# Attention over 112 passes and a tile-by-tile mixing stage: maxima turned as bf16 parts, one-hot codes in six slices, and the mixing stage as one pipelined run

## The chip, the cores and the metric

The kernel runs on one core of a Trainium2 chip. The core has five engines that work side by side and hand over through semaphores: TensorE (PE, matrix multiplications), VectorE (DVE), ScalarE (ACT), GpSimd (POOL) and SyncE (SP), which here only starts transfers (DMA). The metric is the device time of one execution in microseconds, the median of several runs.

## The reference

Two layers over 2 images of 56 x 56 tokens with 256 channels.

```python
# layer 0: attention in 8 heads of 32 channels, keys and values from x padded by reflection
energy = einsum('bhdq,bhdk->bhqk', q, k);  attn = softmax(energy)
x = gamma * einsum('bhdk,bhqk->bhdq', v, attn) + x
# layer 1: t = tokens of x, shape (2, 3136, 256)
n = layernorm(t)                              # no scale, no offset
Q, K, V = n @ Wq.T + bq, n @ Wk.T + bk, n @ Wv.T + bv
scores = einsum('sbf,tbf->bst', Q, K) / 16    # "s" is the image, "b" the place: 2 x 2 scores per place
t = t + einsum('bst,tbf->sbf', softmax(scores), V)
# graph attention over 1,048,576 edges gives each token 4 expert scores; the best 2 of 4 experts are mixed
h = layernorm(t) @ W_gat;  a_src, a_dst = (h * att_src).sum(-1), (h * att_dst).sum(-1)
t = t + sum_e gate_e * (gelu(layernorm(t) @ W1[e] + b1[e]) @ W2[e] + b2[e])
```

## The kernel before

It is five functions that `build` calls one after another: `prepare`, `attend`, `mix`, `general`, `route`. Each has one instruction stream per engine, written out in order by hand, with explicit semaphore waits; at the end of a function all engines meet before the next one starts. A stream is executed strictly in its written order.

**attend** makes layer 0 in 112 passes (`NIT`: 2 images, 8 heads, 7 chunks of 448 queries). A pass n runs over 7 groups i: PE makes scores of 4 key tiles (`scores`, L715), subtracts each query's maximum in the same accumulation (L718, operands `minus` and `mrows`), ACT takes the exponential (`exps`, L635), PE multiplies by the values (`values`, L743). The maxima of pass n+2 are made ahead: PE makes rough bf16 scores ("leads", `leading`, L674) into two PSUM buffers, DVE takes the maximum over each (`maxima`, L914). A lead may start only when the maximum of the lead two before it is read. Passes with an even chunk two ahead have 28 leads, the others 21; each group issues up to two leads, then values, then the other leads, then values and the next scores. `max_of_parts` (L923) joins the maxima of a pass, and at group 4 (`ROWS`) `max_rows` (L682, L688) turns them into a row over all partitions with f32 multiplications by an identity, ACT copies the row as bf16 (`high_part`, L625), and DVE subtracts that from the f32 row in three of four partitions of each group (`max_parts`, L931), so that `mrows` holds the high and the low bf16 part.

Into the same passes other work is woven: at group 1 DVE adds the counts of edge targets (`add_counts`) and writes the one-hot codes of the next pass (`one_hots`: L809, 128 x 2128, and L811, 128 x 1064), which PE multiplies in 19 matmuls at group 0 (`count_targets`, L728). At group 2 PE folds the output of the pass before (`fold_heads`, L697), DVE adds it at group 3 (`add_head`). Passes 0 to 14 and 34 to 49 also hold sorting work on DVE (`edge_work`).

**mix** makes layer 1's attention and the graph's node rows: DVE takes means and variances of all 56 tiles of 112 tokens (`moments`), ACT a square root, DVE the reciprocal; then a loop over 28 places n (a tile of each image) with POOL normalising (L1081), PE transposing (L1153), ACT copying (L1114), PE making queries and keys (L1161) and values (L1167), DVE adding the biases (L1219, L1222), the four dots (L1228), softmax and the weighted sum into `xtok` (L1247). PE waits in a step for the ACT copy of the tile, and POOL waits for PE. Then moments again, and a second loop over 56 tiles: normalise, transpose, two ACT copies (L1126, L1127), the small product with `Wgat` (L1182), DVE copy (L1259). At the end DVE makes `att` products, and SP writes the node rows to memory (L1065).

**general** holds a path taken only on an overflow flag; here it writes neutral states and reads them back. **route** first loads the expert weights with SP (`w1` L1578, `w2` L1579, `b1` L1580, `b2` L1582, `bg` L1585), all counted by `w_in`, on whose full count PE, ACT and DVE wait. Then PE runs the experts over 14 chunks of tokens (L1663, L1674), while POOL gathers node rows (L1608).

Of the kernel before, what the change touches and what calls it, by code (L numbers as in the profile page):

```python
# [17 lines left out]
F32 = mybir.dt.float32  # L18
# [68 lines left out]
def build(nc, a, out):  # L87
    ctx = ExitStack()
    with ctx:
# [29 lines left out]
        mix(nc, a, s, xtok, xhT, nodes)  # L119
        states = ctx.enter_context(nc.sbuf_tensor("states", [QT, TILES, SW], F32))  # L120
        general(nc, a, s, e, states)
        route(nc, a, s, e, xtok, xhT, nodes, states, out)
# [321 lines left out]
def attend(nc, a, s, e, xtok):  # L444
# [6 lines left out]
    with ctx:  # L451
# [24 lines left out]
        high = sb("high", [P, CH], BF16)  # L476
        mrows = sb("mrows", [P, 2, CH], BF16)
        minus = sb("minus", [P, P], BF16)
        lower = sb("lower", [P, 1], F32)
# [37 lines left out]
        high_ok = sem("high_ok")  # L517
# [20 lines left out]
        COUNT, FOLD, ROWS = 0, 2, 4  # L538
        SORT, SPLIT, SWAP, TAKE, LISTS, DONE = 0, 1, 15, 34, 35, 49
# [76 lines left out]
        def _(act):  # L616
# [29 lines left out]
            high_part(0)  # L646
            for n in range(NIT):
                for i in range(GROUPS):
# [4 lines left out]
                    if i == ROWS and n + 1 < NIT:  # L653
                        high_part(n + 1)
# [3 lines left out]
        def _(pe):  # L658
# [18 lines left out]
            def max_rows(m):  # L677

                pe.wait_ge(mx_ok, m + 1)
                par, odd, at = m % 2, m % NCH % 2, 0  # L680
                if odd:
                    pe.matmul(ps_m[:, 0:P // 2], mx[:, 1 - par, 3:4].broadcast_to([P, P]), identf[:, P // 2:P],  # L682
                              start=True, stop=True)
                    at = P // 2
                for t in range(LT[odd]):
                    w = min(P, CH - at)
                    r = P // 2 if (m % NCH == NCH - 1 and t == 3) else P
                    ins = pe.matmul(ps_m[:, at:at + w], mx[0:r, par, t:t + 1].broadcast_to([r, P]), identf[0:r, 0:w],  # L688
                                    start=True, stop=True)
# [94 lines left out]
        def _(dve):  # L784
# [5 lines left out]
            dve.memset(lower[:], -1.0).then_inc(init, 1)  # L790
            dve.wait_ge(init, 6)
            for g in range(4):
                dve.memset(minus[g * HD:g * HD + 2], -1.0)
                ins = dve.memset(lower[g * HD:g * HD + 1], 0.0)
            ins.then_inc(init, 3)
            dve.wait_ge(const, 5)
            dve.wait_ge(init, 9)
# [6 lines left out]
            def one_hots(n):  # L804

                at = slice(n * HC, (n + 1) * HC)
                if n >= 2:
                    dve.wait_ge(hist, n - 1)
                dve.tensor_tensor(onehot[:, n % 2, :, 0:QT], e["row"][:, at].unsqueeze(2).broadcast_to([P, HC, QT]),  # L809
                                  lanes[:].unsqueeze(1).broadcast_to([P, HC, QT]), ALU.is_equal)  # L810
                dve.tensor_tensor(onehot[:, n % 2, :, QT:QT + TILES], e["col"][:, at].unsqueeze(2).broadcast_to([P, HC, TILES]),  # L811
                                  lanes[:, 0:TILES].unsqueeze(1).broadcast_to([P, HC, TILES]), ALU.is_equal)\
                    .then_inc(hot_ok, 1)
# [103 lines left out]
            def max_of_parts(m):  # L917

                dve.wait_ge(lead_max, leads_before(m + 1))
                if m:  # L920
                    dve.wait_ge(mrow, m)
                t = LT[m % NCH % 2]
# [26 lines left out]
            one_hots(0)  # L949
            maxima(0, range(LT[0] * NCH))  # L950
            max_of_parts(0)
            max_parts(0)
            maxima(1, range(LT[1] * NCH))
            max_of_parts(1)
            dve.wait_ge(gamma_in, 16)
# [933 lines left out]
```

## Time and profile before

| | us |
|---|---|
| median of 3 runs (lowest to highest) | 5218.48 (5215.85 to 5221.14) |
| the profiled execution | 5212.77 |
| its span | 5211.0 |
| PE busy | 4489.2 (86%) |
| DVE busy | 3351.5 (64%) |
| ACT busy | 1765.3 (34%) |
| POOL busy | 556.5 (11%) |

The span is that of one execution; "busy" is the sum over an engine's instructions, and PE's ends are modelled. By time, `prepare` takes up to 404 us, `attend` up to 3871, `mix` up to 4403, `general` with the loads of `route` up to 4444, and the experts the rest. PEclk in the rows is TensorE's granted clock as a share of 2.4 GHz; its two levels are 1.2 and 2.4 GHz, so 0.50 is the lower and 1.00 the upper.

### The profile page before, as it was taken

What the parts mean: (1) busy time and instruction counts of PE and PEld (TensorE: products, weight loads), DVE (VectorE), ACT (ScalarE), POOL (GpSimd) and SP (SyncE); (2) the same over time, 40 slices, a digit from 0 to 9 for tenths busy, and PEclk for the clock granted to TensorE, in tenths of its full rate; (3) what the DMA queues carried; (4) which work ended last, traced back from release to release, by engine and by line L of the source; (5) the groups of instructions that cost most, each with busy time, mean ns of one, the idle gap of its engine ahead of it and who ended that gap; (6) DMA issues with size and microseconds to landing.
All of it is one profiled execution on the core that took longest, in us unless ns stands there. A gap on an engine that the chain in (4) does not pass through costs nothing. (4 is left out here: it accounts for less than half of the span.)

```text
span 5211.0 us, 65285 instructions
## 1 busy us (share of the span) xinstructions
PE 4489.2 (86%) x24854; PEld 1830.3 (35%) x24854; DVE 3351.5 (64%) x7417; ACT 1765.3 (34%) x2393; POOL 556.5 (11%) x572
## 2 busy tenths in 40 slices
PE   3546999999999999999999999999976655699999
PEld 1321222333322223333333333333323323466666
DVE  6886777666677666666666666666645551566664
ACT  2321333344433333443343444433431112233332
POOL 5330000000000000000000000000001002777200
PEclk7776999999999999999999999999987765899999
DMA  5323010210101101011011010110000001312000
GB/s 147 118 81 88 1 32 1 39 32 1 32 4 28 32 1 32 1 32 32 1 32 32 1 32 1 32 32 1 1 10 0 0 0 28 35 16 20 10 11 11
DMA packets 109325, 135.38 MB, mean 26 GB/s; under 512 B 49976, under 2 KB 93448, under 8 KB 106984
## 3 DMA queue, kind: packets, MB, share of 16 engines
q1 hardware_dynamic: 98248, 127.78, 9.7%
q0 software_dynamic: 10784, 3.63, 1.5%
q8 instruction: 191, 3.13, 0.3%
q14 instruction: 102, 0.84, 0.1%
HBM read 90.83 MB, written 40.53 MB: 25 GB/s over the span
## 5 line engine op out<-in xcount | busy, mean ns | idle before, releaser
L914 DVE TENSOR_REDUCE part<-ps_a 128x1 f32<-128x448 f32 x2800 | 1624.7, 619 | 1078.9 <-PE ps_a L674 1072.3
L635 ACT ACTIVATE prob<-ps_s 128x896 f32<-128x896 f32 x1344 | 1171.0, 915 | 1778.2 <-PE ps_s L718 1778.2
L743 PE MATMUL ps_o<-prob,vv 128*33 128x448 f32 (+1 forms) x5600 | 1409.4, 559 | 0.0
L674 PE MATMUL ps_a<-ka,qa 128*128 128x448 bf16 x2800 | 864.7, 367 | 192.4 <-DVE part L914 158.2
L715 PE MATMUL ps_s<-qf,kf 32*128 32x448 f32 (+1 forms) x5600 | 820.8, 599 | 1.9 <-ACT prob L635 1.9
L674 PEld LDWEIGHTS ps_a<-ka,qa 128*128 128x128 bf16 x2800 | 216.4, 99 | 1087.3 <-DVE part L914 645.1
L715 PEld LDWEIGHTS ps_s<-qf,kf 32*128 32x128 f32 (+1 forms) x5600 | 235.5, 185 | 528.1 <-issue 417.1
L1674 PE MATMUL ps_y<-we,hid 128*112 128x256 f32 x1792 | 395.6, 380 | 23.5 <-DVE xtok L1702 23.5
L1663 PE MATMUL ps_h<-xhT,we 128*128 128x448 f32 x896 | 348.2, 544 | 62.0 <-DMA bg<-in_ln_beta 54.4
L743 PEld LDWEIGHTS ps_o<-prob,vv 128*33 128x33 f32 (+1 forms) x5600 | 222.1, 109 | 460.5 <-issue 425.0
L1071 POOL MEMSET ident<- 128x128 f32 x1 | 0.2, 204 | 3468.9 <-POOLq L451 3468.9
L1674 PEld LDWEIGHTS ps_y<-we,hid 128*112 128x112 f32 x1792 | 318.4, 178 | 106.9 <-issue 40.0
L1608 POOL DMA_INDIRECT rows<-node_rows,rare_index x336 | 329.9, 982 | 100.5 <-issue 99.7
L718 PE MATMUL ps_s<-mrows,minus 32*128 32x448 bf16 (+1 forms) x2800 | 289.9, 353 | 0.0
L1161 PE MATMUL ps_qk<-wT,xnT 128*112 128x512 f32 x224 | 163.9, 899 | 122.1 <-ACT xnT L1114 122.1
L809 DVE TENSOR_TENSOR onehot<-target_row,lanes 128x2128 bf16<-128x2128 bf16 x112 | 265.1, 2367 | 1.0 <-POOL floor_c L612 1.0
L1623 ACT ACTIVATE hid<-ps_h,be 128x448 f32<-128x448 f32 x224 | 141.6, 633 | 350.9 <-PE ps_h L1663 350.8
L1663 PEld LDWEIGHTS ps_h<-xhT,we 128*128 128x128 f32 x896 | 171.7, 192 | 218.6 <-issue 152.4
L335 PE MATMUL p_p<-xT,w 128*128 128x448 f32 x224 | 109.5, 636 | 125.3 <-ACT full L298 119.0
L1702 DVE SCALAR_TENSOR_TENSOR xtok<-ps_y,gate,xtok 112x256 f32<-112x256 f32 x224 | 92.9, 477 | 186.9 <-PE ps_y L1674 184.0
L811 DVE TENSOR_TENSOR onehot<-target_col,lanes 128x1064 bf16<-128x1064 bf16 x112 | 140.9, 1258 | 0.0
L718 PEld LDWEIGHTS ps_s<-mrows,minus 32*128 32x128 bf16 (+1 forms) x2800 | 88.8, 95 | 147.8 <-issue 147.8
(228 smaller groups left out, 3263.5 us busy)
## 6 DMA issues: line engine op xcount, KB each, us to landing
qf<-q_full SPq DMA_DIRECT2D x64, 392.0 KB, 10.3
qa<-q_parts SPq DMA_DIRECT2D x64, 196.0 KB, 3.8
ka<-k_parts SPq DMA_DIRECT2D x64, 196.0 KB, 5.6
raw<-in_edge SPq DMA_DIRECT2D x8, 1024.0 KB, 5.6
v_rows<-vrow SPq DMA_DIRECT2D x2, 3300.0 KB, 10.0
vv<-v_rows SPq DMA_DIRECT2D x16, 412.5 KB, 12.0
xtok<-in_x SPq DMA_DIRECT2D x2, 3136.0 KB, 22.3
q_full<-full SPq DMA_DIRECT2D x28, 224.0 KB, 2.3
```

The costliest lines, as they stand in the source:

```text
L635: act.activation(prob[:, (n + i) % 2, at, :], ps_s[:, at, 0:CH], ACT.Exp).then_inc(prob_ok, 1)
L674: pe.matmul(ps_a[g % 2][0:w, 0:CH], qa[:, slot, q * P:q * P + w], ka[:, slot, kc * CH:(kc + 1) * CH], start=True, stop=True).then_inc(lead, 1)
L715: pe.matmul(ps_s[0:w, g, 0:CH], kf[r, slot, i * P:i * P + w], qf[r, slot, qs], start=True, stop=False)
L718: ins = pe.matmul(ps_s[0:w, g, 0:CH], minus[r, 0:w], mrows[r, n % 2, :], start=False, stop=True)
L743: ins = pe.matmul(ps_o[o:o + VW, 0:CH], vv[0:r, slot, kt], prob[0:r, (n + i) % 2, g, :], start=(i == 0 and h == 0), stop=(i == KG) if half ...
L809: dve.tensor_tensor(onehot[:, n % 2, :, 0:QT], e["row"][:, at].unsqueeze(2).broadcast_to([P, HC, QT]), lanes[:].unsqueeze(1).broadcast_to( ...
L914: dve.tensor_reduce(part[0:w, m % 2, t, kc:kc + 1], ps_a[g % 2][0:w, 0:CH], AX.X, ALU.max)\
L1161: ins = pe.matmul(ps_qk[img][0:QT, 0:2 * C], xnT[:, par, img * 2 + h], wT[:, h, 0:2].rearrange("p i n -> p (i n)"), start=(h == 0), stop=( ...
L1608: pool.indirect_dma_start(rows[:, c % RB, k - c * CC, :], None, s["node"], bass.IndirectOffsetOnAxis(ap=e["index"][:, k:k + 1].bitcast(U32 ...
L1623: act.activation(hid[:, e % 2, f], ps_h[j % 2][:, 0, 0:CH], ACT.Gelu, bias=b1[:, e, f:f + 1])\
L1663: ins = pe.matmul(ps_h[j % 2][:, 0, 0:CH], w1[:, e, h, f * P:(f + 1) * P], xhT[:, h, c * CH:(c + 1) * CH], start=(h == 0), stop=(h == 1))
L1674: ins = pe.matmul(ps_y[e % 2][0:QT, q // 2, (q % 2) * C:(q % 2 + 1) * C], hid[:, e % 2, f, q * QT:(q + 1) * QT], w2[:, e, f], start=(f == ...
```

## The change

In `attend` the maxima are split into bf16 parts before they are turned. `split_max` (DVE, after `max_of_parts`) writes the high part and the remainder into `mparts`, each maximum widened to 64 pairs, and the turn multiplies `mparts` by a bf16 identity, so that even partitions get the high part and odd ones the remainder; ACT then copies the row straight into `mrows` (`take_rows`), and `high_part` and `max_parts` are gone. `one_hots` is cut into six slices of a quarter (rows) or a half (columns) of the codes, one after each pair of maxima in groups 2, 3 and 4. `mix` becomes one unrolled run over 28 + 3 steps. POOL makes the scales (with a power of -0.5), ACT normalises both times, the second normalisation, turn and product with `Wgat` of a tile follow two and three steps behind its attention, biases are added by PE as a bf16 product with a row of ones (three parts), only the keys are copied out of PSUM, and the node rows leave in two groups. `w1` is loaded in `mix` and kept (`experts`).

```diff
-            def high_part(m):
+            def take_rows(m):
                 act.wait_ge(mrow, m + 1)
-                if m:
-                    act.wait_ge(mrow_ok, m)
-                act.activation(high[:], ps_m[:, 0:CH], ACT.Copy).then_inc(high_ok, 1)
+                if m >= 2:
+                    act.wait_ge(score, (m - 1) * HALVES)
+                act.activation(mrows[:, m % 2, :], ps_m[:, 0:CH], ACT.Copy).then_inc(mrow_ok, 1)
...
-                    ins = pe.matmul(ps_m[:, at:at + w], mx[0:r, par, t:t + 1].broadcast_to([r, P]), identf[0:r, 0:w],
-                                    start=True, stop=True)
+                    ins = pe.matmul(ps_m[:, at:at + w], spread(par, t, r), identb[0:r, 0:w], start=True, stop=True)
...
-            def max_parts(m):
-                dve.wait_ge(mrow, m + 1)
-                dve.wait_ge(high_ok, m + 1)
-                if m >= 2:
-                    dve.wait_ge(score, (m - 1) * HALVES)
-                dve.scalar_tensor_tensor(mrows[:, m % 2, :], high[:], lower[:, 0:1], ps_m[:, 0:CH], ALU.mult, ALU.add)\
-                    .then_inc(mrow_ok, 1)
+            def split_max(m):
+                t = LT[m % NCH % 2]
+                dve.wait_ge(mx_ok, m + 1)
+                widened = mx[:, m % 2, 0:t].unsqueeze(2).broadcast_to([P, t, P // 2])
+                dve.tensor_copy(mparts[:, m % 2, 0:t, :, 0], widened).then_inc(mpart_ok, 1)
+                dve.wait_ge(mpart_ok, 2 * m + 1)
+                dve.tensor_tensor(mparts[:, m % 2, 0:t, :, 1], widened, mparts[:, m % 2, 0:t, :, 0], ALU.subtract)\
+                    .then_inc(mpart_ok, 1)
...
+                        if x % 2 and COUNT + 2 <= i < COUNT + 2 + HOTS // 2 and n + 1 < NIT:
+                            one_hots(n + 1, (i - COUNT - 2) * 2 + x // 2)
...
                     if i == COUNT + 1:
                         add_counts(n)
-                        if n + 1 < NIT:
-                            one_hots(n + 1)
-                    if i == ROWS + 1 and n + 1 < NIT:
-                        max_parts(n + 1)
                 if ahead:
                     max_of_parts(n + 2)
+                    split_max(n + 2)
```

The new streams of `mix` in outline, one step n each, without the start and the tail (the comments are added here, the waits are those of the code):

```diff
+        # GpSimd, k = n + 2
+                pool.wait_ge(measured, k + 1)
+                pool.tensor_scalar(minus_mean[:, at], mv[:, slot, at, 0], -1.0, None, ALU.mult).then_inc(powered, 1)
+                pool.tensor_scalar(var[:, at], mv[:, slot, at, 1], LN_EPS, None, ALU.add).then_inc(powered, 1)
+                pool.wait_ge(powered, 3 * k + 2)
+                pool.tensor_tensor(rstd[:, slot, at], var[:, at], minus_half[:, at], ALU.pow).then_inc(powered, 1)
+                pool.wait_ge(powered, 3 * k + 3)
+                pool.tensor_tensor(shift[:, slot, at], minus_mean[:, at], rstd[:, slot, at], ALU.mult).then_inc(scaled, 1)
...
+        # ScalarE
+                    take_keys(n)                 # 2 copies 112 x 256 from PSUM, after qk_ps
+                    take_turned(n + 1)           # 128 x 448
+                    act.wait_ge(shifted, n + 1)
+                    act.activation(wexp[:], score[:], ACT.Exp).then_inc(exp_ok, 1)
+                    take_features(n - 3)         # 112 x 32
+                    act.wait_ge(scaled, n + 3)
+                    normed(xn, n + 2, n, 0).then_inc(xn_ok, 1)       # 2 x 112 x 256, scale and bias from SBUF
+                    normed(xn2, n - 1, n, 2).then_inc(xn2_ok, 1)     # 2 x 112 x 256
+                    take_hidden(n - 2)           # 128 x 448
...
+        # TensorE
+                    queries_keys(n)              # waits xnT_ok and, for each image, the dots of step n - 1
+                    features(n - 3)              # waits xh_ok (take_hidden) and feat_ok
+                    turn(n + 1)
+                    own_values(n)
+                    turn2(n - 2)
...
+        # VectorE
+                    dve.wait_ge(k_ok, 2 * n + 2)
+                    # 4 dots with q from PSUM, max, subtract -> shifted
+                dve.wait_ge(v_read, n)
+                scales(n + 2, n + 2 if n + 2 < HT else None, n - 1 if n else None, slot)   # 4 bn_stats, 4 bn_aggr
+                    dve.wait_ge(exp_ok, n + 1)
+                    # sum, reciprocal, multiply, then 4 weighted sums with v from PSUM -> v_read
+                if n == EARLY + 4:
+                    node_strengths(0)            # 8 instructions over 2 x 20 tiles; the other 8 tiles at the end
...
+        # SyncE, in mix
+            sp.dma_start(experts["w1"][:], a["W1"].rearrange("e (t p) f -> p e t f", p=P)).then_inc(experts["in"], 16)
-        # SyncE, in route
-            sp.dma_start(w1[:], a["W1"].rearrange("e (t p) f -> p e t f", p=P)).then_inc(w_in, 16)
```

## Rows read from the trace of the kernel before

**Rows 1.** Busy time by stretch: us, busy (instructions) per engine, PEclk, DMA share, GB/s.
```profile
404.00:3871.00 3467.00, 3281.46 (x20720) 1068.52 (x20720) 2322.18 (x4286) 1337.03 (x1680) 0.02 (x1) 0.97 0.09 20
...
3904.00:4256.00 352.00, 222.71 (x557) 110.50 (x556) 189.18 (x564) 38.03 (x70) 32.43 (x53) 0.77 0.00 0
...
4444.00:5211.00 767.00, 730.18 (x2688) 489.85 (x2688) 451.53 (x1296) 242.61 (x333) 317.11 (x332) 0.98 0.13 14
```

**Rows 2.** Timeline of a pass with 28 leads: start, duration, instruction, [idle before].
```profile
3468.07 1.20 PEld L728 LDWEIGHTS ps_m<-onehot 128*112 128x112 bf16 x19
...
3473.72 1.03 PE L715 MATMUL ps_s<-qf,kf 32*128 32x448 f32 x8
...
3473.89 2.37 DVE L809 TENSOR_TENSOR onehot<-target_row,lanes 128x2128 bf16<-128x2128 bf16 x1
...
3478.02 0.36 PE L674 MATMUL ps_a<-ka,qa 128*128 128x448 bf16 x1 [0.82 <-DVE part L914]
...
3478.55 0.36 PE L674 MATMUL ps_a<-ka,qa 128*128 128x448 bf16 x1 [0.17 <-DVE part L914]
...
3479.72 1.03 PE L715 MATMUL ps_s<-qf,kf 32*128 32x448 f32 x8
...
3483.66 1.03 PE L715 MATMUL ps_s<-qf,kf 32*128 32x448 f32 x8
...
3488.52 1.03 PE L715 MATMUL ps_s<-qf,kf 32*128 32x448 f32 x8
```

**Rows 3.** Timeline of a pass with 21 leads, three scores in order.
```profile
3445.05 1.03 PE L715 MATMUL ps_s<-qf,kf 32*128 32x448 f32 x8
...
3450.25 1.03 PE L715 MATMUL ps_s<-qf,kf 32*128 32x448 f32 x8
...
3453.93 1.03 PE L715 MATMUL ps_s<-qf,kf 32*128 32x448 f32 x8
```

**Rows 4.** The page's groups: busy us, mean ns, idle before and its releaser.
```profile
L914 DVE TENSOR_REDUCE part<-ps_a 128x1 f32<-128x448 f32 x2800 | 1624.7, 619 | 1078.9 <-PE ps_a L674 1072.3
```

**Rows 5.** Two stretches of attend, PE alone: us, busy, PEclk, DMA share, GB/s.
```profile
1200.00:1210.00 10.00, 9.92 (x52) 0.83 0.00 1
660.00:690.60 30.60, 29.18 (x182) 0.94 0.00 1
```

**Rows 6.** Timeline of mix: one tile's matmuls and dots, and four tiles' moments.
```profile
4197.91 1.89 PE L1167 MATMUL ps_v<-wT,xnT 128*112 128x256 f32 x8
...
4199.64 0.55 PE L1153 MATMUL ps_t<-ident,xn 112*128 112x112 f32 x4
...
4202.32 0.42 DVE L1228 CUSTOM_DVE_ANT_0 dots<-qk 112x256 f32<-112x256 f32 x1
...
4202.79 0.16 DVE L1231 TENSOR_REDUCE top<-score 112x2 f32<-112x4 f32 x1
...
4204.12 1.80 DVE L1247 SCALAR_TENSOR_TENSOR xtok<-v,wexp,xtok 112x256 f32 x4 [0.16 <-DVE wexp L1240]
...
4254.63 1.41 DVE L1192 BATCH_NORM_STATS2 stats<-xtok 112x6 f32<-112x256 f32 x4 [0.21 <-DVE xtok L1247]
4256.07 0.38 DVE L1195 BATCH_NORM_AGGREGATE mv<-stats 112x2 f32<-112x6 f32 x4
```

**Rows 7.** Groups by line: busy us, mean ns, idle before.
```profile
L308 ACT ACTIVATE vrow<-vtmp,wk 128x256 f32<-128x256 f32 x50 | 25.4, 512 | 88.7 <-DVE vtmp L371 88.7
...
L1114 ACT ACTIVATE xnT<-ps_t 128x448 f32<-128x448 f32 x28 | 15.2, 543 | 1.9 <-PE ps_t L1153 1.8
...
L1606 POOL TENSOR_TENSOR turn<-eps 112x1 f32<-112x1 f32 x14 | 3.5, 252 | 0.3
```

**Rows 8.** Timeline of the end of mix and the start of route.
```profile
4394.59 0.32 SPq L1065 DMA_DIRECT2D node_rows<-nodes  x1
...
4423.30 7.80 SPq L1580 DMA_DIRECT2D be<-in_b  x1
...
4443.77 4.68 PE L1663 MATMUL ps_h<-xhT,we 128*128 128x448 f32 x8 [54.39 <-DMA bg<-in_ln_beta]
```

More of the change, by code:

```diff
@@ L1097, in _, with normed, take_turned @@
         @block.scalar
         def _(act):
+            def normed(dst, m, n, j):
+                for img in range(B):
+                    ins = act.activation(dst[:, m % 2, img], xtok[:, m + img * HT, :], ACT.Identity,
+                                         bias=shift[:, n % 2, j + img:j + img + 1],
+                                         scale=rstd[:, n % 2, j + img:j + img + 1])
+                return ins
+            def take_turned(m):
+                act.wait_ge(turned, m + 1)
+                act.activation(xnT[:, m % 2].rearrange("p b q -> p (b q)"), ps_t[m % 2][:, 0:4 * QT], ACT.Copy)\
+                    .then_inc(xnT_ok, 1)
@@ new lines, in take_keys, with take_hidden @@
+            def take_keys(n):
+                for img in range(B):
+                    act.wait_ge(qk_ps, 2 * n + img + 1)
+                    act.activation(kk[:, n % 2, img], ps_qk[img][0:QT, C:2 * C], ACT.Copy).then_inc(k_ok, 1)
+            def take_hidden(m):
+                act.wait_ge(turned2, m + 1)
+                act.activation(xh4[:, :, :, m * QT:(m + 1) * QT],
+                               ps_t2[:, 0:4 * QT].rearrange("p (i h q) -> p i h q", i=B, h=2), ACT.Copy).then_inc(xh_ok, 1)
@@ new lines, in queries_keys @@
+            def queries_keys(n):
+                pe.wait_ge(xnT_ok, n + 1)
+                for img in range(B):
+                    if n:
+                        pe.wait_ge(dotted, 4 * (n - 1) + 2 * (img + 1))
+                    pe.matmul(ps_qk[img][0:QT, 0:2 * C], onesb[:], bias[:, 0:2].rearrange("p i n -> p (i n)"),
+                              start=True, stop=False)
+                    for h in range(2):
+                        ins = pe.matmul(ps_qk[img][0:QT, 0:2 * C], xnT[:, n % 2, img * 2 + h],
+                                        wT[:, h, 0:2].rearrange("p i n -> p (i n)"), start=False, stop=(h == 1))
+                    ins.then_inc(qk_ps, 1)
@@ L1132, in _, with features @@
+            def features(m):
+                pe.wait_ge(xh_ok, m + 1)
+                if m:
+                    pe.wait_ge(feat_ok, m)
+                for img in range(B):
+                    for h in range(2):
+                        ins = pe.matmul(ps_f[0:QT, img * GF:(img + 1) * GF], xh4[:, img, h, m * QT:(m + 1) * QT], wg[:, h],
+                                        start=(h == 0), stop=(h == 1))
+                ins.then_inc(feat, 1)
+            pe.wait_ge(const, 9)
             pe.wait_ge(w_in, 16 * 9)
@@ new lines, in _, with then, scales @@
+            own_t = Tally(own)
+            def then(ins):
+                own_t.inc(ins)
+                dve.wait_ge(own, own_t.value())
+            def scales(k, first, second, slot):
+                js = ([(0, first), (1, first + HT)] if first is not None else []) + \
+                     ([(2, second), (3, second + HT)] if second is not None else [])
+                if k >= 2:
+                    dve.wait_ge(measured, k - 1)
+                for j, t in js:
+                    own_t.inc(dve.bn_stats(stats[:, slot, j], xtok[:, t, :]))
+                dve.wait_ge(own, own_t.value())
+                for j, t in js:
+                    ins = dve.bn_aggr(mv[:, slot, j], stats[:, slot, j])
+                ins.then_inc(measured, 1)
@@ new lines, in _ @@
+            dve.tensor_copy(bias[64:65], wb_low[64:65]).then_inc(bias_ok, 2)
+            for n in range(HT + 1):
+                slot = n % 2
+                if n < HT:
+                    dve.wait_ge(k_ok, 2 * n + 2)
+                    for q in range(B):
+                        for k in range(B):
+                            dve.tensor_tensor_reduce(dots[:, 2 * q + k], ps_qk[q][0:QT, 0:C], kk[:, slot, k], C ** -0.5, 0.0,
+                                                     ALU.mult, ALU.add, score[:, q, k:k + 1]).then_inc(dotted, 1)
+                    dve.wait_ge(dotted, 4 * n + 4)
+                    then(dve.tensor_reduce(top[:], score[:], AX.X, ALU.max))
@@ L1500, in _, with route @@
                 columns(dve, body)
-def route(nc, a, s, e, xtok, xhT, nodes, states, out):
+def route(nc, a, s, e, xtok, xhT, nodes, states, experts, out):
     ctx = ExitStack()
```

400 lines of the change are left out of this document (195 added, 205 removed).

## The prediction

> **What bounds the kernel now.** I read the stretches first, then single passes on the timeline, then the waits. Three stretches hold nearly all the time. `attend` takes 3467 us with PE busy for 3281 of them; `mix` keeps PE busy for only 223 of 352 us in its first loop at a granted clock of 0.77; the experts at the end are PE again, 730 of 767 us [rows 1]. So `attend` and the experts are worth what PE does and waits, while in `mix` no engine is full: the busy shares of PE, DVE, ACT and POOL in that row are 63, 54, 11 and 9%, and the step is the sum of the hand-overs from one to the next.
>
> In `attend` a group without extras takes 3.94 us from scores to scores in a pass with 28 leads (3479.72 to 3483.66), and the group in which DVE writes the one-hot codes takes 6.00, with two PE waits on the lead maxima, 0.82 and 0.17 us [rows 2]. In a pass with 21 leads it is 3.68 and 5.20 [rows 3].
>
> **The change, `attend`.**
>
> *The turn.* The group that holds it takes 4.86 us against 3.94 without [rows 2]: 0.92 us for four f32 turns of 128 columns. In bf16 each is one matmul instead of two passes. The nearest row is the one-hot product: 19 bf16 matmuls of 56 columns in 1.20 us, 0.063 each [rows 2]. Lower bound: four at that pitch, 0.25 us. Upper: double the pitch for about twice the columns, 0.50. I take 0.36, nearer the row, so 0.56 is saved. PE is the engine that sets the pass, and this sits on it: 111 passes x 0.56 = 62 us (47 to 74).
>
> *ACT and DVE around it.* ACT's copy stays one instruction. DVE loses the 448-wide subtraction and gets two of 256 elements after the last maximum of a pass. These are counted at nothing: DVE waits on PE there, as for 1072 us over its 2800 lead maxima [rows 4]. Without that cover they would cost at most their length, some 0.6 us a pass.
>
> *The slices.* The stall removed is 0.82 + 0.17 = 0.99 us in a pass with 28 leads. The fold in that group then costs 6.00 - 3.94 - 0.99 = 1.07 us, which leaves 5.20 - 3.68 - 1.07 = 0.45 us of stall in the other kind [rows 2, 3]. 63 x 0.99 + 47 x 0.45 = 83 us. What is late next: a quarter of 2.37 us [rows 2] is 0.6 and with a start-up of its own some 0.65 us, so group 3 asks of DVE 4 x 0.62 [rows 4] + 2 x 0.65 + 1.1 for `add_head` = 4.9 us against 3.94 on PE. It runs over by about 1 us, and group 4, where the turn still gives PE some 0.4 us more, absorbs most of it, since PE may be two leads ahead. I leave 0.1 us of stall in 63 passes, 6 us: 77 gained. Bounds: 0 (the stall only moves) and 83. In passes 1 to 14 the sorting work comes on top; there the wait of the code block is longer, and I add 5.
>
> *The clock.* After such a stall the granted clock falls: 0.83 over 10 us, which is a third of it at the lower level, right behind the waits of a one-hot group, and 0.94 over a whole sorting pass [rows 5]. A third of 10 us at half speed costs 1.7 us. 0.97 over all of `attend` [rows 1] is 6% of 3467 = 208 us at the lower level, with the start (some 45 us) in it; the remaining 160 cost up to 80. Much of it follows sorting stalls that stay. I take 24 (0 to 60).
>
> Sum for `attend`: 62 + 77 + 5 + 24 = 168 us.
>
> **The change, `mix`.** It now spans 3873 to 4403, 530 us. Two chains compete for the new step.
>
> *PE.* An f32 pass of 256 columns takes 0.21 us at the upper level, 8 of them end in 1.89 [rows 6], and one of 512 twice that, 0.43. Queries and keys are 8 such, 3.4 us, with two bias matmuls of 512 bf16 columns (no row; half of an f32 pass, 0.21 to 0.27) 4.0. Values: 8 x 0.21 + 2 x 0.15 = 2.0. Two turns of 0.55 [rows 6]. Features, 8 short ones, some 0.9. Sum 8.0 us at the upper level, 16 at the lower.
>
> *The loop through DVE, POOL and ACT.* The dots of step n+1 wait for key copies that ACT makes only after normalising in step n, which waits for POOL's scales, which wait for DVE's moments, which stand behind the dots of step n. Four dots, 0.47 apart: 1.9. Maximum and subtraction: 0.4. Four moments: 1.41 + 0.38 and the gap = 1.85 [rows 6]. POOL: four small instructions, three in a row, 0.25 each [rows 7], with hand-overs 1.2; the power is not in the trace. Below, it costs a small POOL operation, 0.25; above, I allow 1.5 for a function of several steps. Four normalisations at 0.51, the row with a scale from memory [rows 7]: 2.05. `take_hidden` 0.54 [rows 7], two key copies 0.7, hand-overs 0.2. Sum 8.8 us. The normalisation carries a second operand from memory, a bias. The Trainium skill (ScalarE: Activation LUTs, What ACT_TABLE_LOAD costs) says that each such operand adds 93 ns and that back-to-back instructions overlap by as much; by that four take 2.0 us and the sum would be the same within 2 us over 28 steps.
>
> DVE's own step is shorter: 1.9 + 0.4 + 1.85 + 0.6 + 1.8 for the weighted sums [rows 6] + 0.1 = 6.7. So the loop sets the step at 8.8, PE is 8.0 inside it, 91% busy, and I add 0.1 for clock dips: 8.9 (8.1 to 11).
>
> *Start and end.* Weights land 8 us in as before; transposing and copying them, and splitting the bias in seven DVE instructions of 768 elements (some 6 us), beside it, leads to the first queries at about 14 and, at the lower clock, to the first dots at 20 us. Then 27 x 8.9 = 240, the last step 6.7, and the tail (moments, POOL, normalise, turn, copy, features, copy, 8 tiles' strengths) some 12. Node rows: before, 8.2 us from issue to the next function (4394.59 to 4402.8) [rows 8]; now a seventh of the rows is left, some 4. Sum 283 us against 530: 247 gained. The 56 early moments (2 x 26 us), the second loop (over 110 us) and the table loads are in that difference.
>
> **The change, `route`.** PE starts at 4443.77 after the last small load; the issue of `b1` alone held SP for 7.80 us behind the two large loads [rows 8]. One of these, 2 MB, is gone: half of the hold, 4 us (2 to 8). It is on the path, since PE runs from there to the end. In `mix` that load runs beside work that needs no DMA.
>
> **Sum.** 168 + 247 + 4 = 419. 5212.8 - 419 = 4794. The median of the runs shown stands 5.7 us above the profiled execution, so 4800.
>
> **The rivals.**
>
> *PE oscillates in the new loop.* Its gaps are short but come every step. If the granted clock stays at the 0.77 of the old loop [rows 1], PE's 8.0 us become 10.4 and set the step: 28 x 1.5 = 42, to 4842. For it: a dip in `attend` follows gaps of no more than 0.99 us [rows 2, 5]. Against it: the experts run at 0.98 with PE idle for 37 of 767 us [rows 1], and the old loop had a gap of several us per tile. The Trainium skill (TensorE: Matmul & The Clock Gate, A second HAM failure mode: psum-queue depth-cycling) describes a kernel in which frequent micro-idles between matmul groups made the clock go up and down; by that rule this rival would hold. The last two figures speak against it, the first for it. Chance 0.15.
>
> *POOL and ACT set a longer step.* A power of 1.5 us instead of 0.25 and hand-overs of 0.2 more: 8.9 + 1.45 + 0.6 = about 11, 28 x 2.1 = 59, to 4859. Nothing in the trace bounds the power from above. Chance 0.13.
>
> *The stall moves instead of going.* DVE works a little longer in all, and its groups 3 and 4 are now full. If PE waits there as long as it did in group 2, the 77 + 5 and the 24 are lost: 106, to 4906. For it: 4.9 us asked in a 3.94 us group. Against: PE is two leads ahead. Chance 0.07.
>
> *Better than the sum:* PE's 8.0 as the step (25 us), the whole of the dips (36 more) and an 0.25 us turn (12): up to 70, to 4730. Chance 0.12.
>
> *Slower than before.* One mechanism: POOL's power as a routine of many us for each call, at the place where everything in the step waits. It turns the result at 419 / 28 = 15 us more per step. The longest small POOL instruction in the trace is 0.25 us [rows 7]. Chance 0.01. That the change does nothing (some other thing sets the passes) would need PE to gain nothing from fewer matmuls in a stretch where it is 95% busy: 0.01.
>
> **Chances and range.** The forecast (4765 to 4835) has 0.51, the rivals 0.15, 0.13, 0.07, 0.12, 0.01, 0.01. The range 4740 to 4880 leaves out the moved stall and the far end of the better case, some 0.15 to 0.2. Faster by over 0.2% (10 us, about what a measurement here can tell) 0.98, same 0.01, slower 0.01.
>
> **What would show each step.** Group 4's scores 4.3 us apart instead of 4.86; the group after the counts 5.0 instead of 6.00, and no PE wait on L914's successor above 0.4 us; dips in `attend` gone outside the sorting passes. `mix` from its first instruction to `general`'s first in 283 us; weighted sums 8.9 us apart; a granted clock over 0.93 there; POOL's power below 0.5 us. First expert matmul 37 us after `general`'s start instead of 41. I am wrong if the power or the clock is, or if DVE is late in groups 3 and 4.

## The result, and the profile after

| | before | after |
|---|---|---|
| median, us (lowest to highest, runs) | 5217.66 (5215.85 to 5221.14, 4) | 4732.6 (4729.35 to 4737.81, 4) |
| the profiled execution | 5212.77 | 4737.81 |
| ratio of the times (95% interval) | | 0.9071 (0.9055 to 0.9086) |
| `attend` | to 3871 | to 3660: 211 us less |
| `mix` | 530 us | 275 us: 255 less |
| `general`'s first instruction to the first expert matmul | 41.0 us | 33.2 us: 7.8 less |

It is 485 us faster by the medians, 475 between the two profiled executions, and 4732.6 lies 7 us below the lower end of the range, 4740. The direction, the loop that sets the step of `mix` and the place of each gain were as forecast; the two main sizes in `attend` were not.

The same stretches as [rows 1], PE alone (us, busy with instructions, PEclk, DMA share, GB/s): `attend`, all of `mix`, its steady part, the experts; then one sorting pass and a long steady part of `attend`.

```profile
404.00:3660.00 3256.00, 3149.95 (x20273) 0.98 0.10 21
3660.00:3935.00 275.00, 226.22 (x1022) 0.92 0.06 15
3684.00:3875.00 191.00, 167.85 (x773) 0.98 0.00 1
3968.00:4736.00 768.00, 731.49 (x2688) 0.97 0.12 14
...
618.59:649.02 30.43, 29.09 (x186) 1.00 0.00 1
2000.00:3600.00 1600.00, 1595.09 (x10428) 1.00 0.08 19
```

The experts are what they were. In `mix` PE is busy for 88% of the steady part instead of 63% and the granted clock is 0.98 instead of 0.77. From the dots of one step to those of the next the old first loop took 12.4 us on average and had a second loop behind it; the new run does both in steps of 8.72. In the sorting pass and the steady part of `attend` the clock is 1.00, where two stretches of the kernel before had 0.83 and 0.94 [rows 5].

A pass with 28 leads, PE's timeline (start, duration, instruction, [idle before]), the one that answers to [rows 2]:

```profile
2751.86 1.03 PE L722 MATMUL ps_s<-qf,kf 32*128 32x448 f32 x8
...
2755.80 1.03 PE L722 MATMUL ps_s<-qf,kf 32*128 32x448 f32 x8
...
2758.32 0.97 PE L704 MATMUL ps_m<-fold,osb 128*112 128x33 f32 x8
2759.12 0.55 PE L679 MATMUL ps_a<-ka,qa 128*128 128x448 bf16 x2
2759.60 0.95 PE L750 MATMUL ps_o<-prob,vv 128*33 128x448 f32 x4
2760.48 1.03 PE L722 MATMUL ps_s<-qf,kf 32*128 32x448 f32 x8
...
2764.42 1.03 PE L722 MATMUL ps_s<-qf,kf 32*128 32x448 f32 x8
...
2766.93 0.20 PE L691 MATMUL ps_m<-identb,mparts 128*128 128x64 bf16 x1
2766.97 0.33 PE L696 MATMUL ps_m<-identb,mparts 128*128 128x128 bf16 x3
2767.16 0.36 PE L679 MATMUL ps_a<-ka,qa 128*128 128x448 bf16 x1
2767.68 0.36 PE L679 MATMUL ps_a<-ka,qa 128*128 128x448 bf16 x1 [0.17 <-DVE part L927]
...
2768.85 1.03 PE L722 MATMUL ps_s<-qf,kf 32*128 32x448 f32 x8
```

Read it by the spacing of the scores. The group in which PE folds the heads (2755.80 to 2760.48), where the kernel before waited for DVE's block of codes, takes 4.68 us, not 6.00; the wait of 0.82 is gone. The turn's group (2764.42 to 2768.85) takes 4.43, not 4.86. Its four matmuls, one of 64 columns and three of 128, take 0.23 us (2766.93 to the next instruction at 2767.16), and a small wait for DVE stands behind them.

One step of `mix`, rows of ACT, DVE, POOL and PE from one call (same columns):

```profile
3783.04 0.96 PE L1256 MATMUL ps_f<-wg,xhT 128*112 128x16 f32 x8 [1.11 <-ACT xhT L1162]
3783.55 0.42 DVE L1339 CUSTOM_DVE_ANT_0 dots<-ps_qk,kk 112x256 f32<-112x256 f32 x1 [2.86 <-ACT kk L1157]
...
3783.90 0.42 DVE L1339 CUSTOM_DVE_ANT_0 dots<-ps_qk,kk 112x256 f32<-112x256 f32 x1
...
3785.33 1.40 DVE L1300 BATCH_NORM_STATS2 stats<-xtok 112x6 f32<-112x256 f32 x4
...
3786.76 0.38 DVE L1303 BATCH_NORM_AGGREGATE mv<-stats 112x2 f32<-112x6 f32 x4
...
3787.23 0.23 POOL L1130 TENSOR_SCALAR minus_mean<-mv 112x4 f32<-112x4 f32 x1 [6.78 <-DVE mv L1303]
...
3787.85 1.04 POOL L1133 TENSOR_TENSOR rstd<-var,minus_half 112x4 f32<-112x4 f32 x1
...
3788.97 0.20 POOL L1135 TENSOR_TENSOR shift<-minus_mean,rstd 112x4 f32<-112x4 f32 x1
...
3789.20 2.07 ACT L1142 ACTIVATE xn<-xtok,shift,rstd 112x256 f32<-112x256 f32 x4 [3.47 <-POOL shift L1135]
...
3791.18 0.52 ACT L1162 ACTIVATE xhT<-ps_t 128x448 f32<-128x448 f32 x1
...
3791.61 0.63 ACT L1157 ACTIVATE kk<-ps_qk 112x256 f32<-112x256 f32 x2
...
3792.27 0.42 DVE L1339 CUSTOM_DVE_ANT_0 dots<-ps_qk,kk 112x256 f32<-112x256 f32 x1 [2.87 <-ACT kk L1157]
```

From dots to dots, 3783.55 to 3792.27: 8.72 us. The way goes from DVE's dots and moments to POOL's scales, to ACT's normalisations and copies, and back to the dots, and DVE, POOL and ACT each wait for the one before. The power (L1133) takes 1.04 us. PE waits 1.11 us a step, for `xhT`.

The start of `route` on SP, against [rows 8] (start, time of issue):

```profile
3954.28 0.43 SPq L1673 DMA_DIRECT2D we<-in_W  x1
3954.75 2.23 SPq L1674 DMA_DIRECT2D be<-in_b  x1
3957.03 6.36 SPq L1676 DMA_DIRECT2D be<-in_b  x1
```

The issue of `b1` (L1674) is down from 7.80 to 2.23 us, which is 5.6 of the 7.8 us in the table; one load less to issue and an earlier landing of the last small load give the rest.

### The profile page after: what moved, and what is told of

It is laid out like the page before. It is cut to its first block and busy times, and to the rows that moved or that the text cites. A ratio compares the mean times of both kernels' runs of the same rounds, so it can differ in the third digit from the quotient of the medians.

```text
span 4736.0 us, 63788 instructions
## 1 busy us (share of the span) xinstructions
PE 4278.4 (90%) x24518; PEld 1705.7 (36%) x24518; DVE 3301.2 (70%) x7840; ACT 1795.2 (38%) x2487; POOL 542.5 (11%) x586
## 5 line engine op out<-in xcount | busy, mean ns | idle before, releaser
L722 PE MATMUL ps_s<-qf,kf 32*128 32x448 f32 (+1 forms) x5600 | 807.8, 589 | 1.9 <-ACT prob L640 1.9
L822 DVE TENSOR_TENSOR onehot<-target_row,lanes 128x448 bf16<-128x448 bf16 x448 | 314.4, 703 | 0.2
L822 DVE TENSOR_TENSOR onehot<-target_col,lanes 128x504 bf16<-128x504 bf16 x224 | 157.1, 702 | 0.0
L642 ACT ACTIVATE prob<-ps_s 64x448 f32<-64x448 f32 x112 | 60.1, 537 | 229.1 <-PE ps_s L725 229.1
```

What stands on the lines that cost most here:

```text
L722: pe.matmul(ps_s[0:w, g, 0:CH], kf[r, slot, i * P:i * P + w], qf[r, slot, qs], start=True, stop=False)
L822: ins = dve.tensor_tensor(onehot[:, n % 2, gs, base:base + wide], key[:, at].unsqueeze(2).broadcast_to([P, number, wide]), lanes[:, 0:wide ...
```

## The experiments

All were compared with the kernel before, on one chip within each batch; the medians of before were 5218.63, 5219.46 and 5217.09 in the three batches (7, 9 and 9 runs). The changed kernel was measured in a batch of its own, so differences to its 4732.6 are between batches; an interval of the ratio is some 6 to 8 us to either side.

| kernel | median, us | ratio to before (95%) |
|---|---|---|
| turn_alone | 5133.29 | 0.9841 (0.9825 to 0.9857) |
| slices_alone | 5060.12 | 0.9695 (0.9678 to 0.9711) |
| attend_new | 4999.06 | 0.9580 (0.9564 to 0.9596) |
| w1_late | 4742.65 | 0.9093 (0.9077 to 0.9108) |
| slices_245 | 4710.57 | 0.9024 (0.9011 to 0.9036) |
| act_order | 4696.47 | 0.8996 (0.8984 to 0.9009) |
| pow_twice | 4770.2 | 0.9145 (0.9132 to 0.9157) |
| both_moves | 4670.92 | 0.8949 (0.8937 to 0.8961) |
| order_pow_twice | 4722.0 | 0.9049 (0.9037 to 0.9062) |
| lists_spread | 4636.8 | 0.8890 (0.8877 to 0.8902) |

### The halves of `attend`: turn_alone, slices_alone, attend_new

turn_alone has `split_max`, `take_rows` and the bf16 product, with the codes in one block:

```diff
                     if i == COUNT + 1:
                         add_counts(n)
+                        if n + 1 < NIT:
+                            one_hots(n + 1)
...
-                        if x % 2 and COUNT + 2 <= i < COUNT + 2 + HOTS // 2 and n + 1 < NIT:
-                            one_hots(n + 1, (i - COUNT - 2) * 2 + x // 2)
```

> The kernel before with the bf16 turn alone (split_max, take_rows; the one-hot codes stay one block in group 1; mix and route as before). Theory A, from the traces: the turn's group costs 0.73 us less per pass (0.93 us over a plain group becomes 0.20), the stall of the one-hot group stays at 1.33 and 0.71 us and so do the falls of the clock: 0.73 x 111 = 81 us faster, 5137. Theory B, the prediction's term: 0.56 x 111 = 62 us, 5156, and what attend gained beyond the sum came from the clock, which this kernel doesn't gain. Theory C: without the copy and subtraction on the path more than the turn goes, or the falls of the clock go too: over 100 us, below 5117.

slices_alone is the kernel before with the opposite edit. attend_new has both, and the old `mix` and `route`.

> The kernel before with the sliced one-hot codes alone (f32 turn, mix and route as before). Theory A: the stall of the one-hot group was 1.33 us in 28-lead passes and 0.71 in the others, not the 0.99 and 0.45 of the waits: 63 x 1.33 + 47 x 0.71 = 117 us, and all of it goes, since the f32 turn still gives the leads of group 4 some 0.9 us; with the sorting passes and the falls of the clock (33 us) 150 us faster, 5068. Theory B, the prediction's terms: 77 + 5 + 24 = 106 us, 5112. Theory C: the residual wait of 0.31 us in group 4 is there in this kernel too, 130 us, 5088.

> Both changes in attend, mix and route as before. Theory A: 211 us faster as the two traces have it for attend, 5007; 20 us less than the two halves alone add up to, because the short turn leaves DVE late by 0.31 us in 63 passes. Theory B: the halves add up exactly. If the tail after attend runs otherwise than in the two traces (mix is the old one here), the difference to 211 shows it; expected none, within 5 us.

Measured by medians: 85 us faster for the turn, 158 for the slices, 220 for both; between the profiled executions 82, 152 and 212. Theory A, at 81, 150 and 211, fits each about as well as the intervals can tell; the prediction's terms, 62 and 106, don't. The sum of the halves is 24 more than both together by the medians and 22 by the traces (A: 20).

Group by group, from the starts of the scores in passes between 2700 and 2960 us in which the clock doesn't fall, seven groups each:

```
                28 leads                                   21 leads
before          3.93 3.94 6.00 3.94 4.86 3.94 3.86         3.65 3.69 5.20 3.68 4.62 3.68 3.62
turn_alone      3.93 3.94 6.00 3.94 4.08 3.94 3.86         3.65 3.69 5.20 3.68 3.89 3.68 3.62
slices_alone    3.93 3.94 4.67 3.94 4.86 3.94 3.87         3.65 3.69 4.48 3.69 4.61 3.69 3.61
after           3.93 3.94 4.68 3.94 4.44 3.94 3.86         3.65 3.69 4.48 3.69 3.88 3.69 3.61
```

The turn is worth 0.78 and 0.73 us a pass, the slices 1.33 and 0.72. Only the two together show a remainder: group 4 of a 28-lead pass takes 4.44 instead of 4.08. That holds in 47 of the 63 such passes. In the other 16 the maxima of a head's last chunk are turned, whose last tile has 64 rows; there group 4 takes 5.10 us before, 4.28 in turn_alone and 4.44 in the changed kernel, so 0.16 is missing. 47 x 0.36 + 16 x 0.16 = 20 us of the 22.

The sums of the pass lengths (count to count) by kind of pass:

```
                  1 to 14   15 to 33   35 to 48   50 to 109
before            451.6     565.1      449.6      1778.2
turn_alone        437.6     550.6      436.4      1740.7
slices_alone      408.9     541.5      437.6      1703.8
after             407.1     530.4      429.0      1668.7
```

In the sorting passes 1 to 14 the slices alone give 43 us, where 8 x 1.33 + 6 x 0.72 = 15 would be expected of passes without sorting. The other 28 have two causes, and the traces part them. The group of the fold was longer there: 6.95 us instead of 6.00 with 28 leads, 6.08 instead of 5.20 with 21, in passes whose clock stayed up, so 8 x 0.95 + 6 x 0.88 = 13 us. And in ten of the 14 passes the granted clock fell, in none with the slices. Passes 1 to 14 before, in turn_alone and in slices_alone:

```profile
502.20:953.80 451.60, 418.31 (x2592) 0.96 0.08 19
...
501.80:939.40 437.60, 404.46 (x2537) 0.97 0.08 19
...
502.80:911.60 408.80, 399.19 (x2591) 1.00 0.09 21
```

The granted clock falls right behind the stall. turn_alone, two leads behind the block of codes, with the wait that [rows 2] had, and the next scores:

```profile
2732.67 0.36 PE L675 MATMUL ps_a<-ka,qa 128*128 128x448 bf16 x1 [0.82 <-DVE part L916]
2733.20 0.54 PE L675 MATMUL ps_a<-ka,qa 128*128 128x448 bf16 x1 [0.17 <-DVE part L916]
...
2735.31 1.68 PE L718 MATMUL ps_s<-qf,kf 32*128 32x448 f32 x8
```

The scores take 1.68 us instead of 1.03. Three passes of it, this one first (columns as above):

```profile
2722.90:2754.40 31.50, 30.51 (x186) 0.95 0.00 1
2754.40:2781.80 27.40, 26.86 (x179) 1.00 0.00 1
2781.80:2811.50 29.70, 28.71 (x186) 1.00 0.61 137
```

The same 28 leads cost 31.5 us with the fall and 29.7 without; 0.2 of that is the longer turn of a last chunk. Against passes of the same form a fall costs 1.3 to 1.6 us. The number of passes in which the granted clock fell:

```
                  1 to 14   15 to 33   35 to 48   50 to 109   together
before              10          2          7           7         26
turn_alone           8          2          5          12         27
slices_alone         0          0          6           0          6
after                0          0          5           0          5
```

So outside the list passes 35 to 48 the falls belong to the stall of the block: with the slices they are gone, 19 x 1.5 = some 28 us. With the shorter turn they lie in other passes (14 instead of 9 in those without sorting or lists, 13 instead of 17 in the others), and their number is about the same. Passes 0, 34 and 49, which hold work of their own, are left out. That is one trace of each kernel; how much the numbers vary between executions is not shown.

### The place of the slices: slices_245

```diff
-                        if x % 2 and COUNT + 2 <= i < COUNT + 2 + HOTS // 2 and n + 1 < NIT:
-                            one_hots(n + 1, (i - COUNT - 2) * 2 + x // 2)
+                        if x % 2 and i in HOT_GROUPS and n + 1 < NIT:      # (2, 4, 5)
+                            one_hots(n + 1, HOT_GROUPS.index(i) * 2 + x // 2)
```

> The changed kernel with the six slices in groups 2, 4 and 5 instead of 2, 3 and 4, so that group 3 holds add_head and no slice. Theory A: group 4 of a 28-lead pass takes 4.44 us instead of 4.08 (the kernel with the turn alone) because DVE comes out of group 3 late; with 4 maxima and add_head in group 3 (some 3.6 us) and 4 maxima and two slices in group 4 (3.8 us) DVE is in time everywhere, and 63 passes x 0.36 = 23 us are gained: 4710. Theory B: what delays group 4 is the number of leads alone, and the slices only move the wait to group 5 or 6: within 5 us of 4733, with the spacing of group 5 or 6 up by what group 4 loses.

22 us faster than the changed kernel (A: 23, its 0.36 for all 63 passes). Group 4 of 28-lead passes, two scores around the turn:

```profile
2745.90 1.03 PE L723 MATMUL ps_s<-qf,kf 32*128 32x448 f32 x8
...
2749.97 1.03 PE L723 MATMUL ps_s<-qf,kf 32*128 32x448 f32 x8
```

4.07 us, and groups 5 and 6 stay at 3.94 and 3.86. The remainder came from two slices and `add_head` in one group. By the traces the passes give 23 us, 11 of them in passes 50 to 109, as 26 x 0.36 + 8 x 0.16 asks. In passes 1 to 14 it is 7.5 us where the remainder alone would be 2.5, since a sorting pass with 21 leads gains too, 26.69 instead of 27.35. So A's number is met by about 20 us of remainder, not 23, and some 5 of the sorting passes, which A didn't have.

### The step of `mix`: act_order and pow_twice

```diff
-                if n < HT:
-                    take_keys(n)
+                if n == 0:
+                    take_keys(0)
...
+                if 0 <= n - 2 < HT:
+                    take_hidden(n - 2)
                 if n < HT + 1:
                     act.wait_ge(scaled, n + 3)
                 if n + 2 < HT:
                     normed(xn, n + 2, n, 0).then_inc(xn_ok, 1)
+                if n + 1 < HT:
+                    take_keys(n + 1)
                 if 0 <= n - 1 < HT:
                     normed(xn2, n - 1, n, 2).then_inc(xn2_ok, 1)
-                if 0 <= n - 2 < HT:
-                    take_hidden(n - 2)
```

> The changed kernel with ScalarE's order in mix changed: take_hidden goes ahead of the wait for POOL's scales, and the key copies of the next step go between the first and the second normalisation, so that 0.52 + 1.04 us of ScalarE's work leave the loop DVE moments, POOL, ScalarE, dots. Theory A: that loop sets the step of 8.71 us; cut to some 7.2 it is shorter than PE's own work, which then sets it: PE waits 1.11 us in a step now, so 7.6 us, 27 x 1.1 = 30 us gained, 4703. Theory B: the step is set by PE with its hand-overs (the wait for xhT is a by-product) and nothing moves: 4733. Theory C: the keys wait for PE in the middle of ScalarE's queue, the second normalisation and with it the later turn come late: slower, over 4740.

36 us faster (A: 30). The step is 7.31 us, and PE in 180 us of it:

```profile
3680.00:3860.00 180.00, 179.06 (x863) 1.00 0.00 1
```

PE is idle for 0.9 of 180 us, so 7.31 us is PE's own work; the sum of 8.0 was too high. In the changed kernel PE had 1.4 us to spare, and the loop through the other three engines set the step.

```diff
+                pool.tensor_tensor(again[:, at], var[:, at], minus_half[:, at], ALU.pow)
                 pool.tensor_tensor(rstd[:, slot, at], var[:, at], minus_half[:, at], ALU.pow).then_inc(powered, 1)
```

> The changed kernel with POOL's power made twice in each step, the first time into a buffer that nobody reads. Theory A (the loop runs through POOL): the step of 8.71 us grows by the 1.04 us of the power in each of 28 steps and by 0.7 in the others, 29 to 31 us slower, 4763. Theory B (PE or DVE sets the step): under 5 us slower, 4735.

38 us slower, theory A's direction, and 7 us more than its 31. The steps alternate: 9.70 and 10.79 us from first dots to first dots (8.93 and 11.56 from weighted sums to weighted sums), a mean of 10.2 against 8.7. The shorter ones are 0.98 us longer than before, about the power's 1.04, and every second one has 1.1 on top. Over 27 steps that makes 26 us and some 13. A short and a long one as PE has them, then the whole run of steps:

```profile
3779.50:3788.50 9.00, 6.76 (x30) 1.00 0.00 0
3788.50:3799.20 10.70, 10.65 (x36) 0.68 0.01 2
3680.00:3900.00 220.00, 191.52 (x759) 0.84 0.00 1
```

The long one begins behind a wait that has grown from 1.11 us to 2.29, and the same instructions run at half speed:

```profile
3779.99 1.03 PE L1236 MATMUL ps_v<-wT,xnT 128*112 128x256 f32 x4
...
3788.55 1.67 PE L1258 MATMUL ps_f<-wg,xhT 128*112 128x16 f32 x8 [2.29 <-ACT xhT L1164]
3790.06 0.99 PE L1211 MATMUL ps_t<-ident,xn 112*128 112x112 f32 x4
...
3791.05 1.91 PE L1236 MATMUL ps_v<-wT,xnT 128*112 128x256 f32 x4
```

In that slower step PE has hardly a gap (10.65 busy of 10.70 us), and in the next one the clock is back up and PE has a gap again.

### Both causes apart: order_pow_twice

Both edits above together.

> The kernel with ScalarE's new order, and POOL's power twice in each step. In the changed kernel the second power cost 1.5 us a step, not 1.04: PE's wait grew from 1.11 to 2.29 us, and in every second step the granted clock fell behind it, with 2.6 us lost. Theory A (two causes, the loop's length and the clock): here the loop of some 7.3 us becomes 8.3 to 8.4 and PE waits about 1 us a step, as in the changed kernel where the clock stayed at 0.98; so the clock stays up, all steps are alike, and the power costs its 1.04 us: 27 x 1.04 = 28 us over the 4696 of the new order, 4724. Theory B (a second power costs 1.5 us for a reason of its own, such as the engine's queue): 38 us, 4734, with steps of 8.8 us all alike. Theory C: any wait of PE in each step brings the falls back: alternating steps and over 4734.

25.5 us slower than act_order (A: 28). All steps are 8.28 us, 0.97 over 7.31, and PE has idle time in each, with the clock up:

```profile
3680.00:3860.00 180.00, 164.40 (x767) 0.99 0.00 1
```

So a second power costs about its length, and what pow_twice lost beyond that came with the falls of the clock. The wait in a step, of 0.76 us:

```profile
3778.33 0.60 PE L1213 MATMUL ps_t<-ident,xn 112*128 112x112 f32 x4 [0.76 <-ACT xn L1144]
```

### The load: w1_late

```diff
-            sp.wait_ge(w_in, 16 * 9)
-            sp.dma_start(experts["w1"][:], ...).then_inc(experts["in"], 16)
...
             sp.dma_start(alike[:], ...)
+            sp.dma_start(experts["w1"][:], ...).then_inc(experts["in"], 16)
             sp.dma_start(w2[:], ...)
```

> The changed kernel with the load of w1 put back into route, behind alike and ahead of w2. Theory A: the issue of b1 holds SP for 7.8 us again, and the first expert matmul comes 7 to 8 us later: 4740 by medians (the changed kernel: 4733). Theory B, the prediction's term: 4 us, 4737. Theory C: the new mix itself is slowed by the load that runs beside it; then mix is shorter here than 275 us and the time is at or under 4733.

4742.65 against 4732.6 by medians, 10 us slower, with ranges that don't meet (4740.48 at the lowest, 4737.81 at the highest). Its trace has the old hold again:

```profile
3951.45 0.42 SPq L1671 DMA_DIRECT2D we<-in_W  x1
3951.93 0.57 SPq L1672 DMA_DIRECT2D we<-in_W  x1
3952.55 8.35 SPq L1673 DMA_DIRECT2D be<-in_b  x1
```

and 40.5 us from `general`'s first instruction to the first expert matmul (3932.25 to 3972.75). That is 7.3 us. The two ratios to before have intervals that just overlap and come from two batches, so the 10 us lean on the 7.3 of the trace. `mix` ended 2.8 us earlier in this trace, which could look like theory C. 2.3 of it lie ahead of the first dots, 19.4 us behind `attend` instead of 21.6; but act_order, pow_twice and both_moves, which all have the early load, have 19.2 to 19.4 there too (order_pow_twice, with it as well, 22.4). The 27 steps are 0.5 us apart. So nothing here shows that the load slows `mix`, and the early load is worth having.

### A better version: both_moves and lists_spread

> The slices in groups 2, 4 and 5 and ScalarE's new order together, nothing else: the two stretches don't touch each other, so the gains add up, 23 + 30 = 53 us by the theories A, 4680. Rival: one of the two gives nothing, 4703 or 4710.

62 us faster than the changed kernel, against 22 + 36 = 58 apart: they add up.

The passes 35 to 48 still held one lump, `list_rare`: six DVE operations of 0.42 us in a row. lists_spread gives each its own place behind a maximum:

```diff
-                if LISTS <= n < LISTS + CHUNKS and k == 2:
-                    list_rare(n - LISTS)
+                if LISTS <= n < LISTS + CHUNKS and k in LIST_AT:           # (0, 1, 3, 4, 5, 7)
+                    list_rare(n - LISTS, LIST_AT.index(k))
```

> The kernel with both moves, and the six DVE operations that list_rare issues one behind the other in group 0 of passes 35 to 48 spread over the maxima of groups 0 and 1. Theory A (a lump of DVE's work stalls PE, the same work in pieces doesn't): the 14 passes take 428 us now, and at the length of the others of their kind (28.4 and 26.7) 388: 40 us gained, 4631. Theory B: the work is too much for those two groups however it is cut (8 maxima of 0.62 and 2.5 us of list work against 7.9 us of PE), and PE waits as before: 4671. Between them: half is gained, 4650.

34 us faster than both_moves: 4636.8 us. The 14 passes take 392 us instead of 428. Those with 21 leads are at 26.69, like all others of their kind; those with 28 at 29.0, where 28.4 would be free of stall. The granted clock fell in seven of the 14 in both_moves and falls in none here, so of the 36 us some 10 are the clock's. A is right but for 0.6 us in 8 passes. This kernel is 2.0% faster than the changed one, 11.1% than the one before.

## Why the prediction missed

By the profiled executions it promised 419 us and 475 came. Term by term:

| term | predicted | in the traces |
|---|---|---|
| `attend` | 168 | 211 |
| `mix` | 247 | 255 |
| `route` | 4 | 8 |

That is 56 of the 67 us between 4800 and 4732.6. The other 11 are the offset: the profiled execution lay 4.9 us below its median before and 5.2 above it after, while the prediction moved its sum up by 5.7. Nothing about the change is in that.

**The step that failed is the size of two terms of `attend`, the stall and the turn, 21 us each.** First the stall. "The stall removed is 0.82 + 0.17 = 0.99 us" reads the waits in brackets as the whole loss. The starts of the instructions give more. In the kernel before, the fold and the values stand at these times, with the two leads at 3478.02 and 3478.55 between them [rows 2]; the lines at 2758.32 to 2759.60 above are the same place after:

```profile
3476.23 0.97 PE L697 MATMUL ps_m<-fold,osb 128*112 128x33 f32 x8
...
3478.85 0.95 PE L743 MATMUL ps_o<-prob,vv 128*33 128x448 f32 x4
```

From the fold to the first lead it is 1.79 us against 0.80, so 0.99 for the first wait alone: the bracket counts from the end of the fold, and without a wait the lead starts 0.17 us ahead of that end. From the first lead to the values it is 0.83 against 0.48, another 0.35: the two leads run singly, 0.36 each, and not as a pair of 0.55. Together 1.34, which is the 1.33 of the spacing. What the waits did not cover went into the price of the fold: 1.07 us, where the kernel without the stall shows 4.68 - 3.94 = 0.74. From that came 0.45 for the other kind, which is 0.72. So 83 us, called the upper bound, should have been 63 x 1.33 + 47 x 0.72 = 118. The bound failed as well as the value: it was derived from the same waits. Less the 20 of the remainder that is 98, where 77 stood.

**The turn was mis-sized,** 62 instead of 81 to 85 us. The lower bound, 0.25 us for four at the pitch of the one-hot product [rows 2], was nearly what they take, 0.23; I chose 0.36, for twice the columns, and the columns hardly show. (Of the four one has 64 columns, not 128.) And a 28-lead group grows by less than its matmuls' length: 4.08 - 3.94 = 0.14 us; behind a turn the next two leads take 0.48 us from start to start of what follows, in a plain group 0.55. With 21 leads it is 3.89 - 3.68 = 0.21. So the saving, 0.78 and 0.73, lies above even the 0.67 of the bound. In the 16 passes with a last chunk the four take 0.41 us, and the f32 ones took 1.23 instead of 0.99, so the saving is much the same.

**The remainder** was foreseen in kind and place (group 4, by slices plus `add_head` in group 3) and put at 0.1 us, 6 us in all; it was 0.36 in 47 passes and 0.16 in 16, 20 us.

**Sorting passes and clock** stood at 5 + 24 = 29 and came near. The 19 falls that went are worth some 28 us. The reason given for taking only 24 was wrong in part: "sorting stalls that stay" did not bring falls any more, and ten of the 19 were in passes 1 to 14. Beyond plain stall and clock those passes gave some 6 us. So 84 for the turn, 98 for the slices, 28 for the clock and 6 for sorting; the list passes gave 3 less than plain ones and `attend` began 2 us later, which makes the 211.

**`mix`** was right in the loop that sets the step, 8.72 us (8.8, and 8.9 with the dips). Errors cancel inside it: POOL takes 1.97 us and not 1.2, because the power takes 1.04 and not 0.25; the dots with maximum and subtraction take 1.78 and not 2.3, the dots being 0.35 us apart and not 0.47; ACT's three copies with the hand-overs take 1.1 and not 1.4. That the term came within 8 us is luck in these parts. Start to first dots 21 us (20), 27 steps 234 (240), last dots to end 20 (23). PE's own 7.31 was taken as 8.0, which hid how much act_order could give. No run takes apart what the single changes in `mix` are worth; the 255 us are shown for all of them together. The four normalisations took 2.07 us; an estimate from the Trainium skill (ScalarE: Activation LUTs, What ACT_TABLE_LOAD costs) is 2.0 to 2.1, and the trace agrees.

**The rivals.** The clock rival did not come: in the changed kernel PE waits 1.11 us in each step and the granted clock is 0.98. But what it names exists: with a wait of 2.29 us, in pow_twice, the clock falls in every second step. The Trainium skill (TensorE: Matmul & The Clock Gate, A second HAM failure mode: psum-queue depth-cycling) has frequent micro-idles make the clock go up and down: pow_twice agrees with it, at 0.84 over 220 us, the changed kernel and order_pow_twice, at 0.98 and 0.99 with a gap in every step, don't. The power rival named a real cost, 1.04 us of the 1.5 feared, that other terms paid for. The moved stall was there at 20 us, a fifth of the 106 feared. "Better than the sum" had its end at 4730, beside the result, but the result got there another way. Of its three parts only the short turn came, 12 us and 10 more; PE's own work did not set the step, and of the 36 us more from the dips some 4 came. The 21 us of the stall were in none of them.

**`route`**: 7.8 us instead of 4. "Half of the hold" was a split by bytes; the hold went from 7.80 to 2.23 us with one of two equal loads, and w1_late shows 7.3 for this load alone, all effects together.

## What to carry to other kernels

Measure a stall as the spacing of a periodic instruction against a plain period, or against the other kind of pass, not as the sum of the waits in brackets (1.33 us against 0.99 here). Where a slow helper engine does a lump of work inside a tight hand-over, cut the lump at the hand-overs and keep its pieces out of the groups that already hold other extras: cutting gave 158 and 34 us at two places, part of it through the clock, and moving the pieces 22. In a pipelined loop follow the ring that closes through all engines and take out of it what nobody in the ring needs; then compare with the work of the fullest engine alone.

## What the runs showed that I had not expected

- GpSimd's power over 112 x 4 elements takes 1.04 us, where its neighbours of the same size take 0.20 to 0.23.
- The granted clock fell behind PE waits of 0.82 + 0.17 us in some passes of `attend` and not in others, did not fall with 1.11 us in each step of `mix`, and did with 2.29 us in every second step. The length of a gap alone does not decide.
- A stall of 1.33 us brought a fall of the clock in some passes only, and a fall cost as much again, 1.3 to 1.6 us. With a shorter turn the falls lay in other passes, 27 instead of 26 in one trace each, and a block cut in slices ended them in all but the list passes.
- Three bf16 matmuls of 128 columns and one of 64 took 0.23 us, no more for each than one of 56 columns (0.063) [rows 2]; where the last one has 64 rows, the four took 0.41.
- Dots with one operand in PSUM (L1339) come 0.35 us apart, each on its own buffer; before, with both from SBUF into one buffer and a wait between them, 0.47 [rows 6].
